# Second attention of a four-layer kernel: queries of two head groups projected into the two column halves of TensorE

**Profile.** How to read it: one execution, slowest core, us unless ns; L and a number is a source line. 1 busy time by engine, 2 the same in 40 slices (tenths; PEclk the granted TensorE clock), 3 DMA queues, 4 the chain that set the end, 5 groups by cost and what they waited for, 6 DMA issues and landing times.

```text
span 685.9 us, 10200 instructions; the slowest of 8 cores (678.4 to 685.9 us)
## 1 busy us (share of the span) xinstructions
PE 662.5 (97%) x3842; PEld 557.8 (81%) x3842; DVE 448.4 (65%) x830; ACT 340.2 (50%) x746; POOL 120.2 (18%) x122
## 2 busy tenths in 40 slices
PE   7899899999999999999999999999999999999996
PEld 3699688888888888898887788878888889868863
DVE  6777738777776777668685657625555338968533
ACT  3556527666665666556564234535667347511101
POOL 1100011222221222212121000000242235700000
PEclk9999999999999999999999989999999999999899
DMA  8466401111111111111103244403333536675900
GB/s 246 146 205 197 175 1 63 62 63 62 62 64 61 63 62 62 63 61 63 62 1 123 92 161 177 158 27 113 134 124 123 184 124 216 236 272 212 270 39 8
DMA packets 16576, 79.49 MB, mean 116 GB/s; under 512 B 2384, under 2 KB 3664, under 8 KB 9616
## 3 DMA queue, kind: packets, MB, share of 16 engines
q1 hardware_dynamic: 16528, 78.84, 33.6%
HBM read 78.70 MB, written 0.13 MB: 115 GB/s over the span
## 4 chain that ended last, share of the span: by engine, by line
PE 77%; DVE 12%; issue 5%; ACT 3%; DMA 3%; POOL 0%; SPq 0%; POOLq 0%; ACTq 0%; DVEq 0%
PE banks L768 17%; PE banks L770 17%; PE banks L769 17%; PE banks L1019 7%; PE banks L786 5%; PE banks L1108 3%; PE banks L975 3%; PE banks L790 2%; PE banks L1117 2%; DVE w_A_lo L1514 1%; DVE w_B_lo L1514 1%; PE banks L1050 1%; DMA raw_B<-in_w_v 1%; DVE PT_lo L1369 1%; ACT w_B_hi L1239 1%
## 5 line engine op out<-in xcount | busy, mean ns | idle before, releaser
L1760 POOL TENSOR_SCALAR prob<-prob,rinv 128x768 f32<-128x768 f32 x80 | 73.5, 921 | 338.0 <-DVE rinv L1548 338.0
L1324 ACT ACTIVATE PT_hi<-banks 128x384 fp32r<-128x384 f32 x160 | 69.9, 490 | 50.4 <-PE banks L1019 49.9
L1369 DVE TENSOR_TENSOR PT_lo<-banks,PT_hi 128x384 fp32r<-128x384 f32 x160 | 81.1, 548 | 0.9 <-ACT PT_hi L1324 0.8
L1019 PE MATMUL banks<-ident,prob 128*128 128x128 f32 x480 | 66.2, 274 | 2.3 <-DVE PT_lo L1369 1.6
L1536 DVE TENSOR_REDUCE nbias<-banks 128x1 f32<-128x768 f32 x64 | 60.0, 939 | 0.0
L1317 ACT ACTIVATE prob<-banks,nbias 128x768 f32<-128x768 f32 x64 | 58.0, 907 | 4.0 <-DVE nbias L1536 3.3
L1019 PEld LDWEIGHTS banks<-ident,prob 128*128 128x128 f32 x480 | 54.0, 140 | 5.6 <-issue 2.4
L768 PE MATMUL banks<-KX_hi,QX_hi 128*128 128x512 f32 (+1 forms) x160 | 55.6, 348 | 0.0
L769 PE MATMUL banks<-KX_lo,QX_hi 128*128 128x512 f32 (+1 forms) x160 | 54.0, 337 | 0.0
L770 PE MATMUL banks<-KX_hi,QX_lo 128*128 128x512 f32 (+1 forms) x160 | 54.0, 337 | 0.0
L768 PE MATMUL banks<-PT_hi,VX_hi 128*128 128x512 f32 (+1 forms) x144 | 53.0, 368 | 0.0
(11 more groups left out here) (292 smaller groups left out, 1614.6 us busy)
## 6 DMA issues: line engine op xcount, KB each, us to landing
raw_B<-in_w_o SPq DMA_DIRECT2D x15, 1024.0 KB, 5.5
raw_A<-in_w_q SPq DMA_DIRECT2D x12, 1024.0 KB, 5.1
scale<-in_scale_w SPq DMA_DIRECT2D x6, 1024.0 KB, 8.0
raw_A<-in_w_ex SPq DMA_DIRECT2D x4, 1024.0 KB, 4.8
raw_B<-in_w_ex SPq DMA_DIRECT2D x4, 1024.0 KB, 5.5
raw_A<-in_w_gu SPq DMA_DIRECT2D x6, 512.0 KB, 4.1
raw_Q<-in_w_q SPq DMA_DIRECT2D x3, 1024.0 KB, 9.5
pk<-in_packed_w SPq DMA_DIRECT2D x6, 512.0 KB, 7.0
```

The lines of the kernel that those rows point to most:

```text
L1019: m = nc.tensor.transpose(t[:, m_ * P:m_ * P + P], probs(block, u)[:, kk:kk + P], ident[:, :])
L1324: copy(turned_probs(block, u, 0, half), src, ACT.Copy).then_inc(sem("hi"), 1)
L1369: tt_(dst, src, f32(hi_), ALU.subtract).then_inc(sem(done), 1)
L1760: nc.gpsimd.tensor_scalar(p[:, :], p[:, :], rinv[:, u % 4:u % 4 + 1], 1.0, ALU.mult, ALU.mult)\
```

**Timings so far.**

- median of 3 runs: 686.88 us
- span of the profiled execution, slowest core: 685.9 us (all cores 678.4 to 685.9)
- TensorE matmul busy: 662.5 us (97%)
- TensorE weight load busy: 557.8 us (81%)
- VectorE busy: 448.4 us (65%)
- ScalarE busy: 340.2 us (50%)
- chain that ended last: TensorE 77%, VectorE 12%, issue 5%, ScalarE 3%, DMA 3%
- of it on L975, the query projection: 3%

**Task.**

```python
def rms_norm(x, w):
    var = jnp.mean(jnp.square(x.astype(jnp.float32)), axis=-1, keepdims=True)
    return (x.astype(jnp.float32) * jax.lax.rsqrt(var + EPS)).astype(x.dtype) * w
kv = jnp.concatenate([context, latents], axis=1)          # 768 rows
q = (latents @ Wq).reshape(bsz, q_len, HEADS, HEAD_DIM).transpose(0, 2, 1, 3)
k = (kv @ Wk).reshape(bsz, kv_len, KV_HEADS, HEAD_DIM).transpose(0, 2, 1, 3)
v = (kv @ Wv).reshape(bsz, kv_len, KV_HEADS, HEAD_DIM).transpose(0, 2, 1, 3)
q = rms_norm(q, q_norm_w)
k = rms_norm(k, k_norm_w)
qg = q.reshape(bsz, KV_HEADS, groups, q_len, HEAD_DIM)
scores = jnp.einsum('bhgqd,bhkd->bhgqk', qg, k) * scale
probs = jax.nn.softmax(scores.astype(jnp.float32), axis=-1).astype(q.dtype)
out = jnp.einsum('bhgqk,bhkd->bhgqd', probs, v)
return out.transpose(0, 2, 1, 3).reshape(bsz, q_len, HEADS * HEAD_DIM) @ Wo
```

**Patch.**

`QT` and `QN` go. A step `QP` projects two groups at once: the 64 latents are stationary and the weights move, 512 columns at a time; the even group writes partitions 0 to 63 of a bank, the odd group partitions 64 to 127. The result has the queries on partitions, so ScalarE sums the squares along the row, as it does for the keys, and VectorE multiplies by the inverse root mean square. A step `QR`, some steps later, turns the four heads with transposes and splits them into the queries of both groups. The exponential loses its scale, and VectorE's maximum its second instruction. Pairs are projected ahead of the loop and in the iterations of groups 0, 2 and 3, and turned ahead of the loop and in those of groups 0, 2 and 4; query weights are fetched by pairs.

```diff
+def query_slot(g):
+    return "B" if g == 0 else "A" if g % 2 else "Q"
...
     def of_queries(g):
-        return [("W", queries(g))] if g < n_kv else []
+        return [("W", queries(g)), ("W", queries(g + 1))] if g < n_kv else []
+
+    def projected(g):
+        pair = {0: 1, 2: 2, 3: 3}.get(g)
+        return [("QP", pair), *of_queries(2 * pair + 2)] if pair else []
...
-           ("QT", 0), ("W", ("B", "w_o4", 0)), ("KT", 0), ("V", CT, 0), *split(second_k, 2), ("W", ("C", "w_v4", 1)),
-           ("V", CT + 1, 0), ("W", queries(2)),
-           ("QN", 0), *s0, *s1, *x0, *r0, *x1, *r1,
-           ("KN", 0, 1), ("KT", 1), ("KN", 1, 1), ("QT", 1), ("W", queries(3))]
+           ("QP", 0), ("W", ("B", "w_o4", 0)), ("W", queries(3)), ("KT", 0), ("V", CT, 0), *split(second_k, 2), ("W", ("C", "w_v4", 1)),
+           ("QR", 0), ("V", CT + 1, 0), ("W", queries(2)),
+           *s0, *s1, *x0, *r0, *x1, *r1,
+           ("KN", 0, 1), ("KT", 1), ("KN", 1, 1)]
...
-        out += [("T", 2 * g), *of("QN", g + 1), *s0, ("T", 2 * g + 1), *s1, *x0, *x1, *(scaled(g - half - 1) if g > half else []), *r0, *r1,
+        out += [("T", 2 * g), *s0, ("T", 2 * g + 1), *s1, *([("QR", 3)] if g == 4 else []), *x0, *x1, *(scaled(g - half - 1) if g > half else []), *r0, *r1,
...
-                *of("QT", g + 2), *of_queries(g + 4), *(keys[2 * (g - half):2 * (g - half) + 2] if g >= half else []),
+                *projected(g), *(keys[2 * (g - half):2 * (g - half) + 2] if g >= half else []),
                 *([("ck", 0)] if g == half + 2 else []),
-                *([("W", ("C", "w_xk", 0))] if g == 2 else []), *fill(g), ("PV" if g < plain else "PP", g), *brought]
+                *([("W", ("C", "w_xk", 0))] if g == 2 else []), *fill(g),
+                *([("QR", g // 2 + 1)] if g in (0, 2) else []), ("PV" if g < plain else "PP", g), *brought]
...
# TensorE
+                elif k == "QP":
+                    groups = (2 * step[1], 2 * step[1] + 1)
+                    for j in range(2):
+                        pe.wait_ge(sem("dma_" + query_slot(groups[j])), landed["w_q4", groups[j]])
                     g = bank_g()
                     queries_done[0] = c.at("g_done", 1)
-                    for h in range(4):
-                        for kt in range(KT):
-                            at = kt * D + h * HD
-                            m = nc.tensor.matmul(g[:, h * OWN:h * OWN + OWN], raw[slot][:, at:at + HD], XO[:, kt, :],
+                    for kt in range(KT):
+                        for j in range(2):
+                            m = nc.tensor.matmul(g[j * OWN:j * OWN + OWN, :], XO[:, kt, :], raw[query_slot(groups[j])][:, kt * D:kt * D + D],
                                                  start=kt == 0, stop=kt == KT - 1)
                     m.then_inc(sem("g_full"), 1)
-                elif k == "QN":
-                    pe.wait_ge(sem("q_sq"), c.at("q_sq"))
-                    g = bank_g()
-                    for i in range(2):
-                        m = nc.tensor.matmul(g[:, i:i + 1], q_sq[:, i * P:i * P + P], ones[:, 0:1], start=True, stop=True)
-                    m.then_inc(sem("g_full"), 1)
+                elif k == "QR":
+                    pe.wait_ge(sem("g_done"), queries_done[0])
+                    t = bank_t()
+                    queries_done[1] = c.at("t_done", 1)
+                    for h in range(4):
+                        m = nc.tensor.transpose(t[:, h * P:h * P + P], q_nat[:, h, :], ident[:, :])
+                    m.then_inc(sem("t_full"), 1)
...
# ScalarE
+                elif k == "QP":
+                    act.wait_ge(sem("g_full"), c.at("g_full", 1))
+                    g = G[c.even("g_full")]
+                    for h in range(4):
+                        i_ = copy(q_nat[:, h, :], g[:, h * HD:h * HD + HD], ACT.Square, accum_out=q_ss[:, h:h + 1])
+                    i_.then_inc(sem("q_ss"), 1)
+                    act.wait_ge(sem("q_ss"), c.at("q_ss", 1))
+                    copy(q_ss[:, :], q_ss[:, :], ACT.Ln, scale=1.0 / HD, bias=eps[:, :]).then_inc(sem("q_ln"), 1)
                     act.wait_ge(sem("q_ln"), c.at("q_ln", 1))
-                    copy(rq[step[1] % 2][:, :], qvar[:, :], ACT.Exp, scale=-0.5).then_inc(sem("rq"), 1)
+                    copy(q_r[:, :], q_ss[:, :], ACT.Exp, scale=-0.5).then_inc(sem("q_r"), 1)
+                elif k == "QR":
+                    act.wait_ge(sem("t_full"), c.at("t_full", 1))
+                    for j in range(2):
+                        i_ = copy(by_head(QX4[j][0][:, :]), by_group(T[c.even("t_full")], j), ACT.Copy, scale=HD ** -0.5)
+                    i_.then_inc(sem("hi"), 1)
...
# VectorE
+                elif k == "QP":
+                    dve.wait_ge(sem("q_r"), c.at("q_r", 1))
+                    tt_(q_nat[:, :, :], G[c.even("g_full")].rearrange("p (h d) -> p h d", d=HD),
+                        q_r[:, :].unsqueeze(2).to_broadcast([P, 4, HD]), ALU.mult).then_inc(sem("g_done"), 1)
+                elif k == "QR":
+                    dve.wait_ge(sem("hi"), c.at("hi", 1))
+                    for j in range(2):
+                        i_ = stt(by_head(QX4[j][1][:, :]), by_group(T[c.even("t_full")], j), HD ** -0.5, by_head(f32(QX4[j][0][:, :])),
+                                 ALU.mult, ALU.subtract)
+                    i_.then_inc(sem("t_done"), 1)
...
-                    nc.vector.reduce_max(top[:, u % 4:u % 4 + 1], S[u % 2], AX.X).then_inc(sem("s_max"), 1)
...
-                    ts(nbias[:, u % 4:u % 4 + 1], top[:, u % 4:u % 4 + 1], scale, -1.0, ALU.mult, ALU.mult)\
-                        .then_inc(sem("bias"), 1)
+                    nc.vector.reduce_max(nbias[:, u % 4:u % 4 + 1], S[u % 2], AX.X, negate=True).then_inc(sem("bias"), 1)
```

More of the change, by code:

```diff
@@ L164, in adds @@
         return {"g_full": 1, "g_done": 1, "k_sq": 1, "k_ln": 1, "k_r": 1}
[L165 to L168, removed]
+    if k == "QP":
+        return {"g_full": 1, "g_done": 1, "q_ss": 1, "q_ln": 1, "q_r": 1}
+    if k == "QR":
+        return {"t_full": 1, "t_done": 1, "hi": 1}
     if k == "KE":
@@ L358, in queries @@
     def queries(g):
-        return ("B" if g == 0 else "A" if g % 2 else "Q", "w_q4", g)
+        return (query_slot(g), "w_q4", g)
     def of_queries(g):
-        return [("W", queries(g))] if g < n_kv else []
+        return [("W", queries(g)), ("W", queries(g + 1))] if g < n_kv else []
+    def projected(g):
+        pair = {0: 1, 2: 2, 3: 3}.get(g)
+        return [("QP", pair), *of_queries(2 * pair + 2)] if pair else []
     def of_output(g):
@@ L478, in build_program @@
         gate_w = pair(ctx, "gate_w", [P, KT, EXPERTS])
-        top = sb(ctx, "top", [P, 4])
         nbias = sb(ctx, "nbias", [P, 4])
@@ L543, in build_program @@
             XO = sb(scope, "XO", [P, KT, OWN])
-            sb(scope, "beside_XO", [P, KT, OWN])
+            low_odd = sb(scope, "QX4_1_lo", [P, OWN4], F32R)
             PT4 = pair(scope, "PT4", [P, KVT, OWN4])
@@ L550, in build_program @@
             OX4 = sb(scope, "OX4", [P, 4, 2 * OWN], F32R)
-            QX4 = pair(scope, "QX4", [P, OWN4])
+            QX4 = [pair(scope, "QX4_0", [P, OWN4]), (sb(scope, "QX4_1_hi", [P, OWN4], F32R), low_odd)]
             prob4 = [sb(scope, f"prob4{i}", [P, KV]) for i in range(2)]
@@ L555, in build_program @@
             OXP = sb(scope, "OXP", [P, 4, 2 * OWN])
-            q_sq = sb(scope, "q_sq", [P, OWN4])
-            qvar = sb(scope, "qvar", [P, 2])
-            rq = [sb(scope, f"rq{i}", [P, 2]) for i in range(2)]
+            q_ss = sb(scope, "q_ss", [P, 4])
+            q_r = sb(scope, "q_r", [P, 4])
         with ExitStack() as scope:
@@ L598, in build_program @@
         own = slice(0, OWN)
+        q_nat = OXP
         banks = ctx.enter_context(nc.psum_tensor("banks", [P, 8, 512], F32))
@@ L657, in values, with by_group, by_head @@
             return (VX if block <= 2 else VX4[chunk])[part][:, m, :]
+        def by_group(t, j):
+            return t.rearrange("p (h j n) -> p j h n", h=4, j=2)[:, j]
+        def by_head(t):
+            return t.rearrange("p (h n) -> p h n", h=4)
         def pairs_of(bank):
@@ L996, in do @@
                     else:
-                        pe.wait_ge(sem("t_done"), keys_turned[0])
-                        pe.wait_ge(sem("g_done"), queries_done[0])
-                        a = over(QX4, lambda t: t[:, (u % 2) * P:(u % 2) * P + P])
+                        pe.wait_ge(sem("t_done"), max(keys_turned[0], queries_done[1]))
+                        a = over(QX4[u // 2 % 2], lambda t: t[:, (u % 2) * P:(u % 2) * P + P])
                         keys = KX4
@@ L1294, in do @@
                         copy(KX4[0][:, at], T[c.even("t_full", half)][:, 0:3 * P], ACT.Copy, scale=qk_w[:, 2:3]).then_inc(sem("hi"), 1)
-                elif k == "QN":
-                    act.wait_ge(sem("g_done"), c.at("g_done", 1))
-                    copy(qvar[:, :], qvar[:, :], ACT.Ln).then_inc(sem("q_ln"), 1)
```

(17 more changed lines are left out.)

**Effect.** Change in run time: -1.1%.

The changed kernel takes 0.9894 [0.986, 0.9929] of the time of the kernel before: 0.0106 x 685.85 = 7.3 us less, where 685.85 us is the median of six executions of the kernel before. Three of the six executions of the changed kernel ran with a lower granted clock on the cores of one or both dies, and the comparison leaves them out; the other three took 676.82, 677.39 and 679.98 us.

What follows compares the result with a forecast made beforehand. TensorE was taken to bound the second attention: pairs at 4.2 instead of 8.0 us save 15 us over four, some given back late, leaving some 13 us. Forecast 673.5 us, between 667 and 686 us.

Steps and rivals of the forecast that it cites:

- TensorE's work: Second attention, query projection: a pair of groups falls from 8.0 to 4.2 us, 15 us saved over four pairs.
- The tenths: Second attention, pair projection: some tenths of a us added to 3.5 us for changing the array's tiling.
- The rival: Second attention: serial halves plus TensorE stalls of about 1.5 us a pair, 4 us more, 691 us; chance of slower 0.07.
- What is given back: Late second attention, 570 to 590 us: VectorE busy 18.27 of 20 us, so part of the saving returns, leaving some 13 us.
- the last group's 4 us there can shrink by about half: Second attention, 570 to 590 us: of the last group's 4 us saving only about half comes off, VectorE being nearly full.
- The late loads: Second attention: two query loads per pair, now together, or the normalisation chain stall TensorE about 1.5 us a pair.

**Why the prediction was half right.**

The forecast was 673.5 us, 13 us faster, in a range of 667 to 686. The change brought 0.9894 of the time, some 7.3 us. The direction and the range held, the size was nearly twice too large, and the reasons were only partly those that brought the gain: some 4.5 us came from the shorter projection, the rest from a shift of tiles that the forecast did not have. That the range held is in part luck. The projection took some 15.5 us off TensorE's queue, but VectorE, held up by GpSimd, became what TensorE waits for, and about 10 us of it came back.

- **TensorE's work: right.** The forecast was 8.0 us for a pair of groups before, 4.2 after, 15 us less over four pairs, resting on two column halves of the array that run side by side, which no row had shown. The trace after shows both halves starting within 0.01 us of each other and 16 instructions of 512 columns in 3.58 us, plus 0.36 for the turns: some 15.5 us left TensorE's queue. The tenths that the forecast allowed for changing the array's tiling do not show, as eight instructions of one half alone took 3.54 us. With all instructions of one half issued ahead of those of the other a pair took 5.35 us and the kernel 0.9962 of the time before. The rival, serial halves with stalls and 691 us, did not come.
- **What is given back: wrong, and this is the step that failed.** The forecast set it at 2 us, "the last group's 4 us there can shrink by about half". About 10 of the 15.6 us came back on a core whose weights were in time, 6.9 of them in groups 4 to 6: 36.18 us before, 35.30 after, with two projections and three norm sums gone. VectorE's sum over these groups was already 32.67 of 36.18 us before. So 3.5 us was all that could go there while VectorE's sum stayed, against 7.8 that left TensorE; the forecast had looked at one stretch of 20 us and not set VectorE's time against each group's new length. Even that stretch said more: it held the projections of two groups, at 570.95 and 583.09 us, not one, and VectorE left 20 - 18.27 = 1.7 us free in it, so some 5 of the 7 us would come back by that row alone.
- **Main cause of the lost gain.** In these groups VectorE splits packed weights for the feed-forward that follows, in order, ahead of the split of the probabilities that TensorE needs next. One split of the weights takes 3.6 us, of which 2.2 us is waiting out an instruction of GpSimd. Before, TensorE had the query projections meanwhile; after, it waits 2.43, 2.80 and 0.6 us, 5.8 us in all in these groups. Behind the longer wait the granted clock is at the lower of its two levels, 1.2 GHz, for a while; over these groups it averages 0.95, an estimated 0.05 x 35.30 = 1.8 us more. With GpSimd's instruction cut to 64 columns and VectorE's split left whole, groups 4 to 6 took 29.94 us and the kernel 671.6 us, 0.9803 [0.9778, 0.9828] of the time before. (0.9894 - 0.9803) x 685.85 is 6 us, most of what these groups had given back. With VectorE's split cut to 64 columns instead, it took 0.9878: the instruction still lasted 2.45 us beside GpSimd. The same cut of GpSimd in the kernel before was not run; TensorE was busy in 35.42 of 36.18 us of these groups there.
- **The rest of it** lies ahead of group 4: TensorE waits 1.5 us for the first scores, whose queries VectorE splits behind 2.4 us of key weights, and 1.3 us for the second turn of the first group's probabilities. The late loads that the forecast named as part of its rival are real. On the slowest core of the profiled execution they cost a wait of 2.76 us and 3.0 us more in the pair behind it, 5.8 us in all, and on four of eight cores nothing. With these loads left out the kernel took 0.9868, 1.8 us less and not distinguishable from 0.9894; the slowest core was another in each of the three executions behind that ratio.
- **A gain that was not foreseen.** Some two fifths to a half of the measured gain has nothing to do with the projection. The change drops a small tile that had been allocated ahead of all layers' tiles, and every tile behind it moves 32 bytes. The kernel before with only that tile moved away took 0.9948 [0.9928, 0.9969], 3.6 us less; the first attention, which the change does not touch, went from 279.0 to 276.9 us. The changed kernel with an unused tile of that size put back took 0.9935 [0.9907, 0.9963]: 4.5 us is what the projection itself brings (2.5 to 6.4 by the interval). So the gain forecast for the projection, 13 us, was about three times too large, and the placement hid part of the miss.

Still open: the runs show that the place of the weights matters to TensorE, not through which mechanism; one shift, of 32 bytes, was tried and no other.

**What to carry to other kernels.**

Before taking work off the busiest engine, sum the next engine's busy time over each group that will shrink: what the sum leaves is the most that can come off there while that engine's instructions stay as they are, and waits between the two engines shorten that further. Look in that sum for instructions that wait on a third engine, as the profile counts such a wait as busy time. When one engine's instruction is long, see which other engine ran at that moment before cutting it: cutting the instruction that was waited for brought 6 us, cutting the one that waited brought 1, within the noise. Compare stretches that a change does not touch; if they moved, something moved with them, and putting it back alone tells the two effects apart.

**What the runs showed of the hardware.**

- Matmuls of 512 float32 columns on two column halves of the array, issued in turn, ran fully side by side (16 instructions in 3.58 us, 8 of one half alone in 3.54). Issued half after half they did not start in program order across the halves: an instruction of the second half started at 456.00 us, three of the first at 456.43 and later, and 16 took 5.35 us.
- A shift of the stationary weights by 32 bytes in the partition, the moving operand staying, changed a matmul of 256 columns from 282 to 276 ns on average. A stretch of 279 us changed by 2.1 us with the shift of all tiles behind the dropped one. Both held in both directions of the experiment.
- A VectorE instruction on 64 integer columns took 0.33 us ahead of a GpSimd operation on two tiles in SBUF, and 2.45 us beside it, ending with it; at 1,024 columns it is 0.68 us alone and 2.87 beside it.
- With a wait of 2.8 us ahead of its second turn, TensorE's granted clock over group 6 averaged 0.89. After a wait of 2.76 us for late weights on the slowest core the clock was 0.51, and the pair behind took 6.59 us in place of 3.58.
